# Turning y in the FFN of an attention-plus-FFN kernel: VectorE squares and DRAM in place of TensorE, for batches three to eight

**Profile.** One profiled execution on the slowest core, in us unless ns is written; L12 is line 12 of the kernel. 1 busy time (PEld: TensorE's weight loads), 2 busy tenths in 40 slices (PEclk: granted clock), 3 DMA queues, 4 the chain that ended last, 5 costly groups with the idle time before them and its releaser, 6 DMA issues.

```text
span 834.8 us, 12661 instructions
## 1 busy us (share of the span) xinstructions
PE 822.9 (99%) x4220; PEld 700.4 (84%) x4220; DVE 589.8 (71%) x981; ACT 386.0 (46%) x957; POOL 263.2 (32%) x239
## 2 busy tenths in 40 slices
PE   9999999999999999899999999999999999998998
PEld 7888888888888877788888888888888888887897
DVE  6865736935756786887677767776777677777664
ACT  5643633532542365654444444444444444561221
POOL 0000000000000003765555555555555555352121
PEclk9999999999999999999999999999999999999999
DMA  8546537739886546275666666656665665740011
GB/s 307 190 154 200 183 133 219 218 132 184 232 275 186 151 158 238 91 242 184 211 200 188 181 208 203 184 183 208 202 188 180 207 180 160 258 148 1 14 38 51
DMA packets 122000, 147.53 MB, mean 177 GB/s; under 512 B 12624, under 2 KB 76752, under 8 KB 121680
## 3 DMA queue, kind: packets, MB, share of 16 engines
q1 hardware_dynamic: 121936, 146.72, 56.6%
HBM read 96.34 MB, written 50.34 MB: 176 GB/s over the span
## 4 chain that ended last, share of the span: by engine, by line
PE 95%; DVE 3%; ACT 1%; issue 1%; POOL 0%; POOLq 0%; ACTq 0%
PE ps L1237 17%; PE ps L1238 17%; PE ps L1239 17%; PE ps L1376 7%; PE ps L1378 7%; PE ps L1377 7%; PE ps L1343 6%; PE ps L1323 6%; PE ps L1426 1%; PE ps L1425 1%; PE ps L1424 1%; PE ps L1463 1%; PE ps L1462 1%; PE ps L1461 1%; ACT probs L749 1%
## 5 line engine op out<-in xcount | busy, mean ns | idle before, releaser
L601 ACT ACTIVATE part<-ps 128x512 f32<-128x512 f32 x138 | 82.4, 597 | 294.9 <-PE ps L1239 294.9
L509 POOL TENSOR_TENSOR probs<-probs,row_scale 128x512 f32<-128x512 f32 x64 | 69.4, 1084 | 184.5 <-DVE row_scale L1088 184.5
L509 POOL TENSOR_TENSOR bias_mask<-room,mask_neg 128x512 f32<-128x512 f32 x64 | 75.1, 1174 | 123.9 <-DMA room<-bias 123.9
L1376 PE MATMUL ps<-wo_hi,at_hi 128*128 128x512 f32 x256 | 102.4, 400 | 2.7 <-DVE at_lo L825 1.4
L749 ACT ACTIVATE probs<-probs,neg_max 128x128 f32<-128x128 f32 x256 | 99.2, 391 | 9.0 <-DVE neg_max L1072 9.0
L1378 PE MATMUL ps<-wo_hi,at_lo 128*128 128x512 f32 x256 | 100.2, 391 | 0.0
L1237 PE MATMUL ps<-wide_hi,kw_hi 128*128 128x512 f32 x224 | 96.7, 432 | 3.2 <-DVE stage L880 2.6
L1377 PE MATMUL ps<-wo_lo,at_hi 128*128 128x512 f32 x256 | 99.6, 389 | 0.0
L1031 DVE TENSOR_TENSOR resid<-ps,resid 128x512 f32<-128x512 f32 x128 | 84.9, 684 | 20.8 <-PE ps L1378 20.7
L1239 PE MATMUL ps<-wide_hi,kw_lo 128*128 128x512 f32 x224 | 87.9, 392 | 0.0
L1238 PE MATMUL ps<-wide_lo,kw_hi 128*128 128x512 f32 x224 | 87.5, 391 | 0.0
(11 more groups left out here) (134 smaller groups left out, 1698.1 us busy)
## 6 DMA issues: line engine op xcount, KB each, us to landing
k_room<-stage SPq DMA_DIRECT2D x64, 256.0 KB, 2.2
v_room<-stage SPq DMA_DIRECT2D x64, 256.0 KB, 2.5
room<-k_room SPq DMA_DIRECT2D x64, 256.0 KB, 2.8
room<-v_room SPq DMA_DIRECT2D x64, 256.0 KB, 3.5
kraw<-wqk SPq DMA_DIRECT2D x30, 512.0 KB, 5.0
turn_room<-blocks_t SPq DMA_DIRECT2D x224, 64.0 KB, 1.8
probs_t<-turn_room SPq DMA_DIRECT2D x56, 256.0 KB, 4.0
room<-wv SPq DMA_DIRECT2D x16, 512.0 KB, 6.1
```

What stands on the lines that cost most here:

```text
L509: return nc.gpsimd.tensor_tensor(o, a, b, op)
L601: return nc.scalar.activation(o, i, ACT.Copy)
L1376: pe.matmul(ps_o[i][:, :], ah, wh, start=(h == 0), stop=False)
```

**Starting point.**

- time, median of 3: 837.67 us
- the profiled execution's own time: 836.57 us
- its span: 834.8 us
- PE busy: 822.9 us (99%)
- DVE busy: 589.8 us (71%)
- ACT busy: 386.0 us (46%)
- POOL busy: 263.2 us (32%)
- chain that ended last: PE 95%, DVE 3%, ACT 1%
- PE busy in 770 to 820 us: 50.0 us of 50
- granted TensorE clock in every stretch of 10 us from 740 us on: 1.00
- DMA's busy share in 770 to 835 us: 0.00 to 0.14
- turn_room<-blocks_t, 64 KB, median to landing: 1.8 us
- probs_t<-turn_room, 256 KB, median to landing: 4.0 us
- k_room<-stage, 256 KB, median to landing: 2.2 us

**Reference program.**

```python
x = x + attention(layernorm(x), ctx, mask, bias, ...)
y = layernorm(x)
result = einsum('bsi,oi->bso', y, W) + b
q, k = y @ Wq.T, y @ Wk.T            # (.., E=8, DK=32)
w = softmax(sum(q * k, -1) / sqrt(DK))
h = einsum('bsi,eri->bser', y, A)    # R=16
x = x + result + einsum('bse,bser,eor->bso', w, h, Bm)
```

**Modification.** For batches 0 and 1 nothing changes. For batches 2 to 7 the four matmuls with `ident` are gone. VectorE turns y in 32x32 squares into blocks_t right behind the normalising, SyncE stores the squares in four DMAs to turn_room and, once they have landed, loads turn_room into probs_t; ScalarE and VectorE take the high and low parts from there. One semaphore is made of two (stat_out and stat_in become stat_moved) and w_done is new: it tells ScalarE that the W matmuls have read a slot of yt_hi_sb.

```diff
...
@@ -260,7 +260,7 @@
         prod_done, route_sum, route_scaled = sem("prod_done"), sem("route_sum"), sem("route_scaled")
         route_max, route_exp, route_inv = sem("route_max"), sem("route_exp"), sem("route_inv")
         u_done, ut_done, ut_hi, ut_lo = sem("u_done"), sem("ut_done"), sem("ut_hi"), sem("ut_lo")
-        fo_done, result_done = sem("fo_done"), sem("result_done")
+        fo_done, result_done, w_done = sem("fo_done"), sem("result_done"), sem("w_done")
 
         def o_ready(p):
             return NB * (p // NB) + (2 if p % NB < 2 else 4)
...
@@ -308,6 +308,20 @@
         def room_turns(s):
 
             return (s - HEAD_TURNS - (s - HEAD_TURNS) % 2) // 2 + 1
+
+
+        FIRST_ROOM_Y = 2
+
+        def y_trip(b):
+
+            return TAIL_TURNS - HEAD_TURNS + b - FIRST_ROOM_Y + 1
+
+        def y_load(b):
+
+            return (TAIL_TURNS - HEAD_TURNS) // 2 + (b - FIRST_ROOM_Y) // 2 + 1
+
+        def turned_y(b):
+            return probs_t[:, b % 2, :].rearrange("p (c b q) -> p b c q", c=P // SQUARE, b=C)
 
         def pv_bank(s):
 
...
@@ -455,14 +469,28 @@
             for s in range(4):
                 load_v(s)
 
+            def store_squares(parity):
+                rows = turn_room[parity].rearrange("(k c) (q f) -> c k q f", c=SQUARE, f=P)
+                for q in range(P // SQUARE):
+                    sp.dma_start(rows[:, :, q, :], blocks_t[SQUARE * q:SQUARE * (q + 1), parity, :].rearrange(
+                        "p (k f) -> p k f", f=P)).then_inc(blocks_out, 16)
+
             def store_blocks(s):
-                rows = turn_room[s % 2].rearrange("(k c) (q f) -> c k q f", c=SQUARE, f=P)
                 sp.wait_ge(blocks_turned, s - HEAD_TURNS + 1)
                 if room_turns(s) > 1:
                     sp.wait_ge(probs_turned[s % 2], 16 * (room_turns(s) - 1))
-                for q in range(P // SQUARE):
-                    sp.dma_start(rows[:, :, q, :], blocks_t[SQUARE * q:SQUARE * (q + 1), s % 2, :].rearrange(
-                        "p (k f) -> p k f", f=P)).then_inc(blocks_out, 16)
+                store_squares(s % 2)
+
+            def turn_y(b):
+                sp.wait_ge(blocks_turned, y_trip(b))
+                sp.wait_ge(probs_turned[b % 2], 16 * (y_load(b) - 1))
+                store_squares(b % 2)
+                sp.wait_ge(blocks_out, 64 * y_trip(b))
+
+                sp.wait_ge(pv_done, BLOCKS)
+                if b >= FIRST_ROOM_Y + 2:
+                    sp.wait_ge(yt_lo, b - 1)
+                sp.dma_start(probs_t[:, b % 2, :], turn_room[b % 2]).then_inc(probs_turned[b % 2], 16)
 
             def load_turned(s):
                 sp.wait_ge(blocks_out, 64 * (s - HEAD_TURNS + 1))
...
@@ -498,7 +526,10 @@
                     load_turned(s - 1)
                 if j == 3 and LAST_EARLY + 3 + g < PAIRS:
                     load_kraw(LAST_EARLY + 3 + g)
+            turn_y(2)
             for b in range(B):
+                if b + 3 < B:
+                    turn_y(b + 3)
                 sp.wait_ge(result_done, b + 1)
                 sp.dma_start(out[b], resid[:, b, :]).then_inc(stored, 16)
             sp.wait_ge(stored, 16 * B)
...
@@ -795,9 +826,14 @@
             at_high(BLOCKS - 1)
 
             def yt_high(b):
-                act.wait_ge(yt_done, b + 1)
-                copy(yt_hi_sb[:, :, P * (b % 2):P * (b % 2 + 1)],
-                     ps_yt[:, :].rearrange("p (c t) -> p c t", c=C)).then_inc(yt_hi, 1)
+                slot = yt_hi_sb[:, :, P * (b % 2):P * (b % 2 + 1)]
+                if b < FIRST_ROOM_Y:
+                    act.wait_ge(yt_done, b + 1)
+                    copy(slot, ps_yt[:, :].rearrange("p (c t) -> p c t", c=C)).then_inc(yt_hi, 1)
+                else:
+                    act.wait_ge(probs_turned[b % 2], 16 * y_load(b))
+                    act.wait_ge(w_done, b - 1)
+                    copy(slot.rearrange("p b (c q) -> p b c q", c=P // SQUARE), turned_y(b)).then_inc(yt_hi, 1)
 
             yt_high(0)
             act.wait_ge(bm_in, 16)
...
@@ -1107,15 +1143,28 @@
 
             def normalised(b):
                 dve.wait_ge(f_rstd, b + 1)
-                if b >= 2:
+                if b in (2, 3):
                     dve.wait_ge(yt_done, b - 1)
+                elif b >= 4:
+                    dve.wait_ge(blocks_turned, y_trip(b) - 2)
                 nc.vector.tensor_scalar(y_sb[b % 2], resid[:, b, :], mean_var[:, b, 0:1], rstd[:, b:b + 1],
                                         ALU.subtract, ALU.mult).then_inc(y_done, 1)
+
+            def turn_y(b):
+                dve.wait_ge(y_done, b + 1)
+                dve.wait_ge(blocks_out, 64 * (y_trip(b) - (1 if b < FIRST_ROOM_Y + 2 else 2)))
+                nc.vector.transpose(blocks_t[:, b % 2, :].rearrange("p (k b q) -> p k b q", k=P // SQUARE, b=C),
+                                    y_sb[b % 2].rearrange("p (b k c) -> p k b c", b=C, c=SQUARE)).then_inc(blocks_turned, 1)
 
             def yt_low(b):
                 ts = slice(P * (b % 2), P * (b % 2 + 1))
                 dve.wait_ge(yt_hi, b + 1)
-                sub(yt_lo_sb[:, :, ts], ps_yt[:, :].rearrange("p (c t) -> p c t", c=C), yt_hi_sb[:, :, ts]).then_inc(yt_lo, 1)
+                if b < FIRST_ROOM_Y:
+                    sub(yt_lo_sb[:, :, ts], ps_yt[:, :].rearrange("p (c t) -> p c t", c=C),
+                        yt_hi_sb[:, :, ts]).then_inc(yt_lo, 1)
+                else:
+                    squares = [t[:, :, ts].rearrange("p b (c q) -> p b c q", c=P // SQUARE) for t in (yt_lo_sb, yt_hi_sb)]
+                    sub(squares[0], turned_y(b), squares[1]).then_inc(yt_lo, 1)
 
             def result(b):
                 dve.wait_ge(fo_done, b + 1)
...
@@ -1152,6 +1201,7 @@
                 if b + 2 < B:
                     normalise(b + 2)
                     normalised(b + 2)
+                    turn_y(b + 2)
                 q = b % 2
                 if b == 0:
                     dve.wait_ge(bm_hi_done, 1)
...
@@ -1460,13 +1510,12 @@
                     yh, yl = yt(b)[c]
                     pe.matmul(ps_w[b % 2][:, :], yh, fw_hi[:, c, :], start=(c == 0), stop=False)
                     pe.matmul(ps_w[b % 2][:, :], yh, fw_lo[:, c, :], start=False, stop=False)
-                    pe.matmul(ps_w[b % 2][:, :], yl, fw_hi[:, c, :], start=False, stop=False)
+                    m = pe.matmul(ps_w[b % 2][:, :], yl, fw_hi[:, c, :], start=False, stop=False)
+                m.then_inc(w_done, 1)
                 if b > 0:
                     add_adapters(b - 1)
                 if b == 0:
                     output(BLOCKS - 1)
-                if b + 2 < B:
-                    y_transposes(b + 2)
             b = B - 1
             pe.wait_ge(u_done, b + 1)
             pe.transpose(ps_ut[:, 0:P], u_sb[b % 2], ident[:, :]).then_inc(ut_done, 1)
```

More of the change, by code:

```diff
@@ L217, in build @@
         early_in, xt_in = sem("early_in"), sems("xt_in", 4)
-        stat_out, stat_in = sem("stat_out"), sem("stat_in")
+        stat_moved = sem("stat_moved")
         k_in_sem, v_in_sem = sems("k_in", 4), sems("v_in", 4)
@@ L413, in _ @@
                         sp.dma_start(stat_room[0, B * P * i:B * P * (i + 1)].rearrange("(b p) -> p b", p=P),
-                                     t, allow_slow_non_contiguous=True).then_inc(stat_out, 16)
+                                     t, allow_slow_non_contiguous=True).then_inc(stat_moved, 16)
                 if n == 20:
-                    sp.wait_ge(stat_out, 32)
-                    sp.dma_start(room[:, 4096:6144], stat_room.to_broadcast([P, 2 * B * P])).then_inc(stat_in, 16)
+                    sp.wait_ge(stat_moved, 32)
+                    sp.dma_start(room[:, 4096:6144], stat_room.to_broadcast([P, 2 * B * P])).then_inc(stat_moved, 16)
                 if n in (22, 24):
@@ L906, in x_normed @@
             def x_normed(i, q):
-                dve.wait_ge(stat_in, 16)
+                dve.wait_ge(stat_moved, 48)
                 dve.wait_ge(ln_in, 16)
```

**Estimate beforehand.** TensorE bounded FFN's batches before; the new VectorE loop, 10.2 us (9.5 at best) against 7.07, would set the pace. Five loops of 9.9 delay y(7) by 13.9 us, less 4.5 absorbed: 9.4 later, 846.5 us predicted, range 841.5 to 852.

**Effect.** The kernel now needs 1.7% more time.

| | before | after |
|---|---|---|
| time, median | 836.92 us (5 runs, 836.54 to 838.87) | 851.8 us (5 runs, 851.21 to 853.17) |
| ratio, 95% interval | | 1.0173 (1.0162 to 1.0185) |
| the profiled execution's span | 834.8 us | 850.0 us |
| low part of y(2) starts | 779.08 us | 782.54 us |
| low part of y(7) starts | 816.58 us | 836.77 us |

A forecast was written before the change was run, and what follows sets the result against it.

The forecast's parts named there:

- VectorE's order makes a loop: FFN: low part of y(b+2) stands ahead of the statistics of y(b+3), so a loop of 10.2 us exceeds TensorE's 7.07.
- The other outcome that the forecast weighed: FFN: trip from turned squares to landed load under 4 us, hidden by y's early start; 835.1 us; chance of faster 0.07.
- the late y: FFN, batch 7: low part of y at about 830.5 us instead of 816.6, moving the end by 9.4 us.
- The matmuls' saving: TensorE in FFN: four turning matmuls cost 0.43 us a batch; six batches give back 2.6 us if nothing new is waited for.
- The length of a lap: FFN loop: 2.36 + 0.55 + 0.70 + 3.0 + 2.6 + 0.60 + 0.4 = 10.2 us; five loops taken at 9.9.
- best case: FFN loop with each landing at its best: 9.5 us instead of 10.2.
- the write of 2.2 us from the FFN: Load in the FFN loop: a write of the same 256 KB took 2.2 us with queues nearly idle, so load taken as 2.6.
- absorbed: End of FFN: y's lead of over 4 us and no further loop behind the last batch absorb about 4.5 us.
- the first trip: Start of the FFN loops: the first low part comes at about 781 us instead of 779.
- a lower clock: TensorE in FFN: the sum assumed that idle TensorE takes no lower clock.

**Why the forecast held, and which term was too small.**

**Which way, and the mechanism: right.** The forecast said that VectorE's order makes a loop, because the low part of one y, which now waits for a trip through DRAM, stands ahead of the statistics of the next y. One round of it, from one low part to the next, is a lap here. This is the main cause of the 14.9 us. A lap of 10.31 us in the chain of waits of the changed kernel holds no piece of TensorE's, where a batch took 7.50 us before. With VectorE's low part of y alone moved behind the low part of u, trips and turns kept, the kernel took 835.78 us, against 837.77 for the kernel before on the same chip; the same move in the kernel before gave 837.97. ScalarE's wait for the load is a link of the lap and not what closes it: the kernel of 835.78 us leaves ScalarE's order as it was, and with ScalarE's high part of y moved behind its copies instead the kernel took 856.26 us. The traffic does not set the pace: with the load issued ahead of the stores, from other data and with every DMA kept, the kernel took 836.9 us. The other outcome that the forecast weighed, 835.1 us, wanted a trip under 4 us; an ordinary one took 5.7 to 6.1.

**Where TensorE waits: not foreseen.** The forecast let the late y hold TensorE. In the profile 9.4 of TensorE's 10.5 us of waiting, all four of its long waits, are for the low part of u (a batch's h times its weights w), which VectorE takes right behind the turn of the next y, and so behind the same wait for the trip. The forecast had no such term. In the sum this changed little, because y itself was nearly as late: the low part of y(7) was done at 837.46 us, 0.6 us ahead of its first use at 838.06, where it had been 5.5 us ahead before the change. So the low part of u ahead of the wait, with the laps as they are, would gain an estimated 0.6 us at most, from these two times; no run tried it. The fifth lap, from y(6) to y(7), is not in the chain of waits, which goes from the turn of y(7) over the low part of u to TensorE at 830.28 us and stays there nearly to the end. That the sum by way of y(7) comes out so close is in part luck.

**The matmuls' saving, 6 x 0.43 = 2.6 us: right.** With the loop broken, batches followed each other in 7.06 us instead of 7.50. In the changed kernel the saving buys nothing, since TensorE waits 10.5 us.

**The length of a lap: the term that was mis-sized.** The forecast added a lap up to 10.2 us and then took 9.9, between that and a best case of 9.5. Measured, the five laps between the low parts of y(2) and y(7) were 11.34, 10.45, 10.31, 11.75 and 10.38 us, 10.85 in the mean. An undisturbed lap was near the full sum. The best case leaves about 2.0 us for the load, where the kernel before had taken 2.8 us at least for the same transfer. Nor is the write of 2.2 us from the FFN, as the forecast had it: those writes were issued between 21 and 319 us, and the FFN's own of 256 KB took 2.0. The load took 2.85 us in the lap of 10.31 and not 2.6. The Trainium skill's page "DMA: Bandwidth & Descriptors", section "Anatomy of one DMA — SWDGE (gpsimd) path", has, for a DMA issued from GpSimd, a fixed 2.0 us plus bytes at 436 GB/s and says that most of the fixed part is the confirmation that the last byte landed; by it 256 KB would be an estimated 2.6 us. The loads here, issued from SyncE, took 2.64 to 2.98, a little above it.

Two of the five laps were 1.0 and 1.4 us longer, and their surplus is in the stores. SyncE's queue in an ordinary lap and in the longest one (start us, us):

```profile
797.56 1.78 SPq L475 DMA_DIRECT2D turn_room<-blocks_t  x4
800.66 0.34 SPq L493 DMA_DIRECT2D probs_t<-turn_room  x1
...
818.33 3.12 SPq L475 DMA_DIRECT2D turn_room<-blocks_t  x4
822.76 0.34 SPq L493 DMA_DIRECT2D probs_t<-turn_room  x1
```

From the first store to the load 3.10 us pass in the one and 4.43 in the other. In the long lap another queue moved something meanwhile. DMA queues in 818 to 823.5 us (packets, MB, share of 16 engines):

```profile
q1 hardware_dynamic: 576, 0.26, 20.3%
q8 instruction: 1, 0.02, 1.6%
```

In the three kernels with the full trip, 18 trips in all, six had stores that took 4.0 us or more to the load's issue. In those six, and in no other, an instruction transfer of 0.02 MB stood in the stores' stretch. Where the load went first, the two of six loads with such a transfer beside them took 3.2 us and the others 2.7 to 2.9. In the 18 trips the two things go together each time, but that is no experiment: no run took the instruction transfers away, and the cause is not shown. The Trainium skill's page "Runtime: NRT & Kernel Launch", section "Instruction fetch mechanics", says that an engine's instructions are refilled in blocks of 16 KiB by a DMA queue that its sequencer drives, and calls the cost mostly hidden. The size fits. Whether such a refill is what held these stores back no run here shows.

**The sum.** The forecast let the low part of y(7) move by 13.9 us and 4.5 of it be absorbed. It moved by 20.2 us, 816.58 to 836.77. Of these, 1.7 were there before the first turn of y and within the 2.2 us scatter of six profiles; 1.7 came from the first trip (forecast about 2); 54.2 - 5 x 7.50 = 16.7 came from the laps (forecast 12.0). 5.0 were absorbed (forecast 4.5), nearly all of it the lead of y(7), from 5.5 to 0.6 us. 1.7 + 1.7 + 16.7 - 5.0 = 15.1 us, beside 15.2 between the two spans. So the laps, 4.7 us over the forecast, carry most of the 5.3 us between the forecast 846.5 us and the measured 851.8, which lies just under the upper bound of 852: 2.4 us came from an ordinary lap of 10.38 in place of 9.9, and 2.3 from the two long ones, which no term foresaw. The 14.9 us between the medians leave about 1.4 more than the 13.5 from the last turn of the attention to the end (121.9 - 108.4); where that comes from is open.

**The clock.** The forecast left a lower clock out of its sum, rightly. The granted clock, 1.00 (2.4 GHz) before, did fall, to 0.87, 0.96, 0.89 and 0.77 in the stretches from 790 to 830 us, where TensorE had been busy 6.3 to 8.6 us of 10 after 10 of 10 before. But in that time the chain runs past TensorE. Where TensorE is on it again, from 830 us on, the clock was 1.00 in 830 to 840 us and 0.93 in the last 10.

**What to carry to other kernels.**

When a short on-chip step is replaced by one of long latency, follow its result to the first in-order engine that waits for it, and look at what stands behind that wait in the program: if the input of the next round is made there, latency sets the pace (here 10.3 us a lap against 7.1 us of work), whatever the lead of two batches seems to promise. Moving the wait behind the work that feeds the next trip gave back all 14.9 us and 2.0 more at no cost in instructions. A gain of 0.43 us a batch asks for a trip hidden entirely; and a lap should be summed with ordinary landings, not with the best ones.

**What the runs showed of the hardware.**

Stores of four times 64 KB, normally on land 3.1 us after the first issue, took 4.0 to 4.8 us in the 6 of 18 trips in which an instruction transfer of 0.02 MB fell into the same stretch. That the transfer is the cause is not shown.

A VectorE subtraction of 128x512 float32 with both inputs in SBUF took 0.95 to 1.50 us instead of 0.69 in the five laps in which it started inside GpSimd's operation of 1.28 us; each time it ended 0.55 or 0.56 us after that one. The Trainium skill's page "SBUF — State Buffer", section "SBUF: two separate sides", says that a VectorE operation with two SBUF inputs and a GpSimd operation that reads SBUF exclude each other for a whole instruction. The trace agrees: the subtraction took the rest of GpSimd's time plus most of its own 0.69 us. A normalising, with one input of 128x512, started at 773.82 us in the changed kernel, 0.07 us behind the start of the same operation of GpSimd, and took 1.51 us instead of 0.55. With one input in PSUM, as y's low part was taken before the change, it was not held up: in the kernel before, the low part that started at 786.58 us took 0.69 us in the middle of this operation (timeline of GpSimd in the kernel before):

```profile
786.28 1.29 POOL L509 TENSOR_TENSOR stage<-resid,room 128x512 f32<-128x512 f32 x1 [4.88 <-DVE resid L1123]
```
